# First maximum rows issued on ACT's DMA queue, and unread products on TensorE ahead of and between the first score units

**Profile.** How to read it: one execution, slowest core, us unless ns; L and a number is a source line. 1 busy time by engine, 2 the same in 40 slices (tenths; PEclk the granted TensorE clock), 3 DMA queues, 4 the chain that set the end, 5 groups by cost and what they waited for, 6 DMA issues and landing times.

```text
span 386.6 us, 6987 instructions
## 1 busy us (share of the span) xinstructions
PE 328.8 (85%) x2646; PEld 190.8 (49%) x2646; DVE 233.3 (60%) x550; ACT 192.7 (50%) x397; POOL 107.3 (28%) x183
## 2 busy tenths in 40 slices
PE   4779858989899998788848799999989389899994
PEld 2446523434343343333436457777676246565663
DVE  5787768888888888615424033223320858658765
ACT  3365237787777878587416822223226443314221
POOL 5526102125223323134168402322343200100000
PEclk9889958999999999999889989999999889999998
DMA  7779992130205003250051263000001200000000
GB/s 171 178 188 211 212 220 61 30 115 28 113 2 168 4 2 106 62 167 3 2 190 44 60 177 100 16 9 19 17 14 59 68 2 0 1 2 0 29 1 27
DMA packets 35635, 27.80 MB, mean 72 GB/s; under 512 B 5436, under 2 KB 32880, under 8 KB 35602
## 3 DMA queue, kind: packets, MB, share of 16 engines
q1 hardware_dynamic: 33718, 25.34, 26.0%
q0 software_dynamic: 1280, 1.88, 1.4%
q10 hardware_dynamic: 604, 0.14, 0.2%
HBM read 11.89 MB, written 5.26 MB: 44 GB/s over the span
## 4 chain that ended last, share of the span: by engine, by line
PE 60%; DVE 10%; SPq 8%; issue 7%; ACT 6%; DMA 5%; POOL 4%; POOLq 0%; DVEq 0%; ACTq 0%
PE psum L1594 11%; PE psum L1409 11%; PE psum L1625 7%; PE psum L1578 6%; SPq L482 4%; PE psum L1613 4%; PE psum L1380 3%; PE psum L1356 3%; POOL rows_in L687 3%; PE psum L1348 2%; PE psum L1421 2%; ACT ot_sb L788 2%; DVE nmax L1015 2%; DMA qcat<-nmax_t 1%; PE psum L1358 1%
## 5 line engine op out<-in xcount | busy, mean ns | idle before, releaser
L1015 DVE TENSOR_REDUCE nmax<-psum 128x2 f32<-128x1024 f32 (+2 forms) x88 | 104.5, 1215 | 21.6 <-PE psum L1356 13.2
L813 ACT ACTIVATE parts<-psum 128x512 f32<-128x512 f32 (+1 forms) x88 | 44.7, 573 | 11.0 <-PE psum L1380 10.1
L1138 DVE TENSOR_TENSOR qcat<-psum,qk_r 128x320 f32<-128x320 f32 x32 | 15.7, 491 | 44.8 <-ACT qk_r L858 44.6
L1594 PE MATMUL psum<-p_more,kcat 128*128 128x320 f32 x128 | 41.8, 468 | 0.7 <-DVE p_more L1129 0.7
L858 ACT ACTIVATE qk_r<-psum 128x320 f32<-128x320 f32 x32 | 14.0, 438 | 48.4 <-PE psum L1594 48.4
L710 POOL DMA_INDIRECT rows_back<-qcat,back_at x24 | 22.9, 953 | 55.0 <-ACT qcat L849 50.1
L1625 PE MATMUL psum<-h_t,kcat 128*128 128x512 f32 x64 | 30.1, 596 | 0.7 <-ACT h_t L828 0.7
L1356 PE MATMUL psum<-kcat,qcat 64*128 64x512 bf16 x128 | 25.9, 401 | 5.4 <-DVE nmax L1015 4.9
L1594 PEld LDWEIGHTS psum<-p_more,kcat 128*128 128x128 f32 x128 | 22.9, 196 | 13.9 <-issue 5.2
L1380 PE MATMUL psum<-qcat,kcat 64*128 64x256 bf16 x256 | 25.5, 279 | 2.8 <-ACT p_more L813 1.3
L813 ACT ACTIVATE qk<-psum 128x512 f32<-128x512 f32 (+1 forms) x40 | 20.6, 567 | 13.5 <-PE psum L1380 6.9
(11 more groups left out here) (211 smaller groups left out, 605.0 us busy)
## 6 DMA issues: line engine op xcount, KB each, us to landing
kcat<-parts SPq DMA_DIRECT2D x18, 192.0 KB, 5.5
qcat<-parts SPq DMA_DIRECT2D x24, 128.0 KB, 4.9
kcat<-ones_b SPq DMA_DIRECT2D x8, 192.0 KB, 5.1
kcat<-in_L_ffn_wi_gate_dram SPq DMA_DIRECT2D x6, 256.0 KB, 3.6
kcat<-in_L_ffn_wi_up_dram SPq DMA_DIRECT2D x6, 256.0 KB, 3.9
kcat<-in_L_ffn_wo_dram SPq DMA_DIRECT2D x6, 256.0 KB, 4.7
parts<-in_L_ffn_w_dram SPq DMA_DIRECT2D x3, 512.0 KB, 5.6
rows_in<-zeros SPq DMA_DIRECT2D x1, 1290.0 KB, 5.7
```

The lines of the kernel that those rows point to most:

```text
L813: act.activation(p_slots[u % NPT][:, 0:w], s2_bank(s2_place[u])[:, 0:w], ACT.Exp, scale=SCALE).then_inc(p_in, 1)
L1015: dve.tensor_reduce(dst[:, :, n * g:n * (g + 1)], src.rearrange("p (r q k) -> p r q k", r=PAR, q=n), AX.X, ALU.max, negate=True).then_inc( ...
L1138: dve.tensor_tensor(hh[:, e % 2, f, 0:SLOTS], bank(3 + 2 * (i % 2))[:, 0:SLOTS], sg[:, i % 2, 0:SLOTS], ALU.mult).then_inc(hh_in[0], 1)
L1594: ins = pe.matmul(bank(2 + 2 * (i % 2) + m)[:, 0:SLOTS], w_t[e][:, m, f * P:(f + 1) * P], xs_t[:, e % 2, :], start=True, stop=True)
```

**Old kernel.**

| what | value |
|---|---|
| median of 3 runs | 388.1 us (387.92 to 389.05) |
| time of the profiled execution | 388.39 us |
| its span | 386.6 us |
| mean granted TensorE clock | 0.953 |
| PE busy | 328.8 us (85%) |
| DVE busy | 233.3 us (60%) |
| ACT busy | 192.7 us (50%) |
| SPq, share of the chain that ended last | 8% |
| DMA, share of that chain | 5% |

**Computes.**

```python
q = _heads(x @ Wq + bq); k = _heads(x @ Wk + bk); v = _heads(x @ Wv + bv)
att = jnp.einsum('bhqd,bhkd->bhqk', q, k) * scale
att = jnp.where(causal[None, None], att, -jnp.inf)
y = jnp.einsum('bhqk,bhkd->bhqd', jax.nn.softmax(att, axis=-1), v)
qc = _heads(x @ Wcq + bcq)
kc = _heads(cross_input @ Wck + bck); vc = _heads(cross_input @ Wcv + bcv)
attc = jnp.einsum('bhqd,bhkd->bhqk', qc, kc) * scale
y = y + jnp.einsum('bhqk,bhkd->bhqd', jax.nn.softmax(attc, axis=-1), vc)
...
x = x + jnp.tanh(g_xattn[0]) * _L0_xattn_ref(_layernorm(x, axis=-1), ctx_512, ...)
```

**Change tried.** SyncE issued the two DMAs of the maximum rows for every part; those of part 0 are now issued by ACT, after its tanh of the gates, under the same two waits. SyncE lays out batch 3 straight after the wait for the turn of part 0. TensorE gets a helper `keep_busy`, which multiplies zeros by zeros into bank 7 (128 x 128 weights, 512 columns, bf16); nothing reads what it writes. It is called for 10 products as soon as `zeros` is set, ahead of the wait for the constants; for 6 ahead of the lead; and for 1 after each of the first 14 entries of the lead. The clearing of bank 7 on VectorE moves from entry 1 to entry 16 of pass 1 and waits for the last of these products. The semaphore `zero_in` is split in two (`zero_in` for `zeros`, `ones_in` for `ones_b`).

```diff
--- before.py
+++ after.py
@@ -227,6 +227,8 @@
         in_late = sem("in_late")
         consts = sem("consts")
         zero_in = sem("zero_in")
+        ones_in = sem("ones_in")
+        busy_done = sem("busy_done")
         pad_in = [sem(f"pad_in{n}") for n in range(B)]
         perm_in = sem("perm_in")
         tanh_in = sem("tanh_in")
@@ -439,6 +441,13 @@
             if b == 0:
                 eng.wait_ge(self_in, 16 * NPROD)
 
+        def max_rows(n):
+
+            for par in range(PAR):
+                r, first = 3 * PP * 2 * par, 64 * par + M_ROW
+                dst = qcat[first:first + 2 * GROUP + 1:GROUP, n // 2]
+                yield dst[:, PP * (n % 2):PP * (n % 2 + 1), :], nmax_t[r:r + 3 * PP * 2, n % 2, :]
+
         NG = NHEAD // QUAD
         STEPS = 3 * QUAD // 2
         TURN_AT = 1
@@ -481,7 +490,8 @@
                     for dst, src in (q, k):
                         sp.dma_start(dst, src).then_inc(cat_in[b], 16)
 
-            sp.wait_ge(zero_in, 2)
+            sp.wait_ge(zero_in, 1)
+            sp.wait_ge(ones_in, 1)
             pad(0)
             sp.wait_ge(early_in, 1)
             for dst, src in lay_out_k(0, S, KW):
@@ -528,14 +538,11 @@
             zero_rows = [(rows_in, ZW), (rows_back, 4 * D)]
             for n in range(NPART):
                 sp.wait_ge(s1_free, turn_at[n] + 1)
-                for par in range(PAR):
-                    r = 3 * PP * 2 * par
-                    first = 64 * par + M_ROW
-                    dst = qcat[first:first + 2 * GROUP + 1:GROUP, n // 2]
-                    if n % 2 == 0 and par == 0:
+                if n > 0:
+                    if n % 2 == 0:
                         sp.wait_ge(pad_in[n // 2], 16 * 4)
-                    sp.dma_start(dst[:, PP * (n % 2):PP * (n % 2 + 1), :],
-                                 nmax_t[r:r + 3 * PP * 2, n % 2, :]).then_inc(mrow_in[n], 16)
+                    for dst, src in max_rows(n):
+                        sp.dma_start(dst, src).then_inc(mrow_in[n], 16)
                 if n == 0:
                     lay_out_batch(3)
                 if n == 1:
@@ -591,7 +598,7 @@
                                      fill=1.0, base=0, channel_multiplier=1))
             const(pool.memset(half_neg[:, :], -0.5))
             const(pool.memset(c_t[DC:DC + 1, 0:SC], 1.0))
-            pool.memset(ones_b[:, :], 1.0).then_inc(zero_in, 1)
+            pool.memset(ones_b[:, :], 1.0).then_inc(ones_in, 1)
 
             def rstd_group(i, first, end):
 
@@ -614,7 +621,7 @@
             link(pool.memset(mask_b[:, :], 0.0))
             const(pool.affine_select(out=mask_b[:, :], in_=mask_b[:, :], pattern=[[-1, P]], compare_op=ALU.is_ge,
                                      fill=NEG, base=0, channel_multiplier=1))
-            pool.wait_ge(zero_in, 2)
+            pool.wait_ge(ones_in, 1)
             const(pool.affine_select(out=upto_b[:, :], in_=ones_b[:, 0:P], pattern=[[1, P]], compare_op=ALU.is_ge,
                                      fill=0.0, base=0, channel_multiplier=-1))
             const(pool.iota(iota_e[:, :], pattern=[[1, E]], base=0, channel_multiplier=0,
@@ -780,6 +787,10 @@
                         act.activation(parts[:, i, 0, :], dst, ACT.Copy).then_inc(high_act, 1)
             act.wait_ge(in_w, 16 * N_IN_W)
             act.activation(tanh_g[:, :], gates[:, :], ACT.Tanh).then_inc(tanh_in, 1)
+            act.wait_ge(pad_in[0], 16 * 4)
+            act.wait_ge(s1_free, turn_at[0] + 1)
+            for dst, src in max_rows(0):
+                act.dma_start(dst, src).then_inc(mrow_in[0], 16)
 
             def take_values(n):
                 act.wait_ge(pv_done, n + 1)
@@ -1017,9 +1028,9 @@
                                       AX.X, ALU.max, negate=True).then_inc(s1_free, 1)
                     if i == split_after[b]:
                         split_max(b)
-                if i == 1:
-
-                    wait_taken(dve, max(j for j in range(len(jobs)) if job_bank[j] == O_BANK))
+                if i == LEAD - 2:
+
+                    dve.wait_ge(busy_done, 1)
                     dve.memset(bank(O_BANK), 0.0).then_inc(o_clear, 1)
                 for n in sums_after.get(i, ()):
                     divide(n)
@@ -1267,6 +1278,16 @@
 
         @block.tensor
         def _(pe):
+            zeros_b = zeros[:, 0:2 * P + BANK // 2].bitcast(BF16)
+
+            def keep_busy(n, place):
+
+                for i in range(n):
+                    ins = pe.matmul(bank(place), zeros_b[:, 0:P], zeros_b[:, P:P + BANK], start=True, stop=True)
+                return ins
+
+            pe.wait_ge(zero_in, 1)
+            keep_busy(10, O_BANK)
             pe.wait_ge(consts, 1)
 
             def project(j):
@@ -1423,6 +1444,8 @@
 
             ROUNDS = 2 + CT
             wait_taken(pe, max(j for j in range(N_FIRST) if job_bank[j] < 4))
+            wait_taken(pe, max(j for j in range(N_FIRST) if job_bank[j] == O_BANK))
+            keep_busy(6, O_BANK)
             done = 0
             while done < pass1_before(0):
                 if done == 2:
@@ -1431,6 +1454,10 @@
                 if done < N_TO_MIX:
                     project(N_FIRST + done)
                 done += 1
+                if done < LEAD - 3:
+                    ins = keep_busy(1, O_BANK)
+                if done == LEAD - 4:
+                    ins.then_inc(busy_done, 1)
             for j in range(N_FIRST + done, len(jobs)):
                 project(j)
             wait_taken(pe, len(jobs) - 1)
```

**After the run.** Run time went up by 0.74%.

| | before | after |
|---|---|---|
| median, 40 runs each, taken together | 389.12 us | 391.98 us |
| ratio of after to before, 95% interval | | 1.0074 (1.0056 to 1.0092) |
| profiled execution, time / span | 388.39 / 386.6 us | 392.41 / 390.6 us |
| mean granted TensorE clock | 0.953 | 0.947 |

The kernel became slower by 0.74%, some 2.9 us. The forecast was 1.6 us faster.

The account below looks back on a forecast made before the run. The prediction took TensorE to bound what follows the first 60 us, so -0.5 us (earlier landing) and -1.1 us (higher clock) sum to -1.6 us, carried to the end: 386.5 us, range 384.3 to 389.0.

Parts of the forecast that it names:

- The issue was said to be hardly late: First maximum rows: turned maxima copied by 46.71 us, SyncE issues at 46.82; moving the issue to ACT gains a few tenths.
- The landing was guessed at 3.5 to 4.5 us on the other queue: First maximum rows, landing on another queue: 3.5 to 4.5 us expected, against 5.01 behind SyncE's layout transfers; a guess.
- The rows were to land 0.5 us earlier: First maximum rows: landing some 0.5 us earlier than before, though the turn comes some 1.2 us later; first term, -0.5 us.
- The products were to delay the turn by about 1.2 us: TensorE before the turn: 13 products add about 2.7 us, a higher clock gives back 1.0 and 0.5; turn 1.2 later.
- The 6 products ahead of the lead: TensorE ahead of the lead: 6 products, about 0.2 us each at full clock, fall into an idle stretch and cost little.
- Higher clock after the wait: TensorE, 53 to 60 us: shorter idle time lets part run at full clock; gain bounded to about 1.5 us, 1.1 taken.
- The slower way named in the prediction: Clock falls at 26 and 50 us, ACT's rows land slowly, products pure cost: about 390.5 us; slower given 0.16.

**Why the change made the kernel slower, and where the prediction went wrong.**

The main cause is the queue of the first maximum rows. Issued by ACT, while SyncE issues the next batch's twelve layout transfers at the same time (12 are issued, not the 24 for a batch given ahead of the diff), the rows land later than when SyncE issues them ahead of those transfers. Moving the issue alone took the kernel to 1.011 of its time before (1.005 to 1.017), and in kernels ended after the first attention it cost 2.8 us. With the whole change in place, but the next batch's layouts held back until the rows have landed, the kernel took 1.0004 (0.9983 to 1.0024) instead of 1.0074. The unread products alone gave 1.0024 (0.9972 to 1.0077), no difference that can be measured, and in the kernels ended after the first attention 0.2 us.

Point by point:

- **The issue was said to be hardly late: right.** SyncE issued the rows at 46.82 us, 0.11 us after the turned maxima were copied. There was nothing to win there, and ACT needed 2.05 us for the two issues, SyncE 1.68.
- **The landing was guessed at 3.5 to 4.5 us on the other queue: wrong, and this is the step that failed.** From the second issue it took 6.91 us in the kernel after, 6.92 with the queue moved alone, 7.17 in the kernel after with more unread products near its end, and 5.21 in an execution where the turn (TensorE's transpose of the maxima, which has to be over before their rows can be issued) came at 48.1 us and not at 44.3. SyncE's took 5.01 in the kernel before and 2.96 in the kernel with the products alone, where the turn came late too. With the same moment of issue (48.8 us) and the same end of the lead the rows landed at 52.7 us on SyncE's queue and at 55.3 on ACT's; with an early turn (44.3 us) at 52.25 and 53.14. The guess treated a second queue as a way past the transfers under way, and the landing as a time that runs from the issue. The DMA engines were full (a share of 1.10 from 30 to 60 us), and the rows came out when the batch under way was through: at 52.3 to 52.8 us in every trace with SyncE's queue, whether first issued at 45.96 or at 48.81 us, and at 52.58 on ACT's queue with nothing issued behind them. On SyncE's queue the order of issue had put the rows ahead of the next batch; the second queue gave that up, and they landed 0.5 to 2.7 us later than 52.58. The Trainium skill, DMA: Bandwidth & Descriptors, "Rules for kernel authors", says that DMAs spread over SyncE, ScalarE and GpSimd run on the same 16 engines and interleave, so that this saves issue time alone; the trace agrees, with the landing at 5.2 to 7.2 us on ACT's queue. The same page, "Queues, rings and completion order", says that the semaphore increment lands only after every earlier write of that DMA engine, across its queues; no run here separates that from plain sharing.
- **The rows were to land 0.5 us earlier: not what its own terms give.** A turn 1.2 us later and a landing of 4.0 us in place of 5.01, less a few tenths at the issue, come to about no gain; only the low end of the guess, 3.5 us, gives 0.5. Measured, they landed 0.37 us later in the profiled execution.
- **The products were to delay the turn by about 1.2 us: too small.** They delayed it by 2.1 us, 48.17 us against 46.10, where the clock before the lead had been alike. The 6 products ahead of the lead were to fall into an idle stretch, but TensorE had none there: its projections ran up to the lead. The 6 cost 1.46 us and stand behind one more wait, of 0.78 us, for the last projection in their bank: the lead began at 25.16 us instead of 22.85. Inside the lead the account came out: from its first unit to the turn 23.0 us with the products and 23.25 without, since the clock stayed full and paid for them. The delay cost nothing with SyncE's rows, which landed at 52.7 us all the same; with ACT's it moved the issue and the landing. What the 10 products at the start do by themselves no run shows.
- **Higher clock after the wait, 1.1 us gain: not there.** With the products alone TensorE's wait for the rows fell from 3.26 to 0.89 us, and the granted clock was still 0.50 from 54 to 60 us. TensorE had been busy for only 1.52 of the 4 us from 50 to 54. The first product with the values came at 62.47 us against 62.54.
- **The slower way named in the prediction** (the clock falls at 26 and 50 us as before, ACT's rows land slowly in the crowded DMA engines, and the products are pure cost) had the rows and the fall at 50 us right. At 26 us the clock stayed full with the products. It counted the products as the cost, where the queue was, and its 390.5 us is short of the 392.0 measured.

A second suspect, the clock late in the kernel, can't be the whole, but it is not excluded as a part. In the profiled execution after, the clock was 0.51 from 342 to 349 us, and 1.00 in the one before; the first product with the values came even 0.4 us earlier. Taken alone the two traces say that the loss is late. The kernels ended after the first attention say otherwise: they have no such stretch, and they lose 2.8 us with ACT's queue alone and 1.8 us with the whole change. Six more unread products at the late stretch went with a full clock there, yet the kernel was at 1.0086 (1.0033 to 1.0139). The fall doesn't need the products either: with the queue moved alone the clock was 0.51 from 342 to 345 us.

Single executions mislead about the front as well, since one program met its falls at different moments: the kernel after had its turn at 44.27 us in one execution, and ended after the first attention it had it at 48.13, with half the clock from 16 to 19 us where the other had 1.00. The Trainium skill, TensorE: Matmul & The Clock Gate, Part 1, says that the number of matmuls at the low clock varies from run to run of one kernel; these traces agree. Which executions fall late, and how often, the runs don't tell.

What stays open: how the loss comes about over the whole kernel. The first half accounts for about 1.8 us of the 2.9, a loose size; the rest may be the late clock or the scatter. In two pairs of executions whose turn came at the same moment on either queue, ACT's is behind by 1.8 us (late turn) and by 0.5 us (early turn) when the maximum rows of the last part are issued, near 163 us. And in all profiled executions of full kernels the rows that the first mixture of experts gave back are loaded at 296.4 to 297.3 us; from there to the end it took 89.6 to 90.0 us in the kernel before, with the products alone and with the next batch held back, but 91.1 to 94.2 us in the three kernels with ACT's queue and the next batch issued beside it. Why a late landing at 53 us should go with a longer last stretch, or whether three executions on either side agree by luck, no run shows.

How ACT's late landing divides is plainer in the traces. With the next batch held back the rows landed at 52.58 us, when the batch under way was through, and the next batch added 0.5 us (early turn) to 2.7 us (late turn) to that. Yet the first product with the values stayed at 62.1 us with the next batch held back, so the return of the time to that of before rests on the runs and not on that trace.

**What to carry to other kernels.**

When the DMA engines are full, a small urgent transfer is best placed in front of the bulk on one queue; a second queue doesn't carry it past the bulk and lets what is issued later compete with it. If it must go on another queue, hold the bulk back until it has landed; here that cost nothing, at 1.0004 of the time before. Before you explain a small difference by two traces, check on a second execution that the front and the clock in them are typical: here the pair of traces pointed 300 us away from the first maximum rows, where the experiments found most of the loss.

**What was not expected of the hardware.**

- The moments at which TensorE's clock falls differed between executions of the same instructions: the same program up to the turn took it to 44.27 us in one execution and to 48.13 us in another.
- A DMA's time from issue to landing on one queue shrank as much as the issue was delayed. SyncE's rows landed at 52.8 us when first issued at 46.82 us and at 52.7 us when issued at 48.81, as the transfers ahead of them had to be through first. A second queue didn't change that: with nothing issued behind them ACT's rows landed at 52.58 us.
- A wait of TensorE of only 0.89 us was still followed by 0.50 of the clock. VectorE's reductions had set the pace of the units around it, so that TensorE was busy for only 1.52 us from 50 to 54 us.
